# First attention by half blocks: normalisations moved to GpSimd, the softmax division moved behind the output projection

**Profiler page.** One profiled execution on the slowest core, in us unless ns is written; L12 is line 12 of the kernel. 1 busy time (PEld: TensorE's weight loads), 2 busy tenths in 40 slices (PEclk: granted clock), 3 DMA queues, 4 the chain that ended last, 5 costly groups with the idle time before them and its releaser, 6 DMA issues. The chain is left out here.

```text
span 2318.8 us, 47375 instructions
## 1 busy us (share of the span) xinstructions
PE 2124.5 (92%) x18132; PEld 1265.5 (55%) x18148; DVE 1401.2 (60%) x3866; ACT 1094.3 (47%) x1779; POOL 723.6 (31%) x1413
## 2 busy tenths in 40 slices
PE   6786999999997999997999969999969999899998
PEld 4533777777774444443666644444436666444443
DVE  6965566676665555553888847777648888221211
ACT  3422455555553444442577743333327777432322
POOL 2233344444442001012577630010145765210100
PEclk9998999999999999998899989999979999999999
DMA  2001000000000000002433300000033333000000
GB/s 64 1 7 52 3 3 3 3 3 3 3 3 15 1 0 1 0 1 68 119 105 103 104 15 0 1 1 1 0 106 102 107 98 87 1 5 9 5 9 9
DMA packets 56034, 70.85 MB, mean 31 GB/s; under 512 B 8258, under 2 KB 43682, under 8 KB 55298
## 3 DMA queue, kind: packets, MB, share of 16 engines
q1 hardware_dynamic: 54834, 66.55, 10.1%
q0 software_dynamic: 976, 1.28, 0.3%
HBM read 52.88 MB, written 14.68 MB: 29 GB/s over the span
## 5 line engine op out<-in xcount | busy, mean ns | idle before, releaser
L1294 DVE TENSOR_REDUCE L3a_neg_max<-L3a_R 128x4 f32<-128x1024 f32 x128 | 154.6, 1219 | 34.0 <-PE L3a_R L1098 33.3
L1294 DVE TENSOR_REDUCE L2a_neg_max<-L2a_R 128x4 f32<-128x1024 f32 x128 | 154.6, 1219 | 33.0 <-PE L2a_R L1098 32.4
L379 PE MATMUL L1f_Y<-L1f_hidden,ffn_weights 128*128 128x512 f32 x320 | 162.2, 596 | 1.1 <-ACT L1f_cwT L599 1.1
L445 ACT ACTIVATE L2f_activated<-L2f_G,zero 128x512 f32<-128x512 f32 (+1 forms) x104 | 71.4, 687 | 188.4 <-PE L2f_C L370 145.0
L503 DVE TENSOR_TENSOR L1f_hidden<-L1f_C,L1f_activated 128x512 f32<-128x512 f32 x128 | 88.5, 691 | 117.8 <-ACT L1f_activated L445 116.9
L445 ACT ACTIVATE L1f_activated<-L1f_G,ffn_weights 128x512 f32<-128x512 f32 x128 | 87.9, 687 | 143.8 <-PE L1f_C L370 143.4
L1185 ACT ACTIVATE L2a_expT<-L2a_R,zero 128x1024 f32<-128x1024 f32 x128 | 139.9, 1111 | 32.0 <-PE L2a_R L1110 31.8
L1185 ACT ACTIVATE L3a_expT<-L3a_R,zero 128x1024 f32<-128x1024 f32 x128 | 139.9, 1111 | 31.8 <-PE L3a_R L1110 31.5
L495 DVE SCALAR_TENSOR_TENSOR L3f_hidden<-L3f_U,ffn_weights,L3f_activated 128x512 f32<-128x512 f32 x32 | 23.8, 746 | 214.1 <-ACT L3f_activated L445 214.1
L363 PE MATMUL L1f_G<-L1f_xnT,ffn_weights 128*128 128x512 f32 x280 | 143.1, 596 | 0.0
L1518 PE MATMUL L1a_G<-L1a_3R_R_and_4z_u,L1a_R_and_u 64*64 64x72 f32 x3072 | 120.6, 226 | 18.0 <-DVE L1a_3R_R_and_4z_u L1772 14.0
(11 more groups left out here) (489 smaller groups left out, 4852.8 us busy)
## 6 DMA issues: line engine op xcount, KB each, us to landing
L2a_q_stack<-L2a_scratch SPq DMA_DIRECT2D x32, 288.0 KB
L2a_k_stack<-L2a_scratch SPq DMA_DIRECT2D x96, 96.0 KB
L3a_q_stack<-L3a_scratch SPq DMA_DIRECT2D x32, 288.0 KB
L3a_k_stack<-L3a_scratch SPq DMA_DIRECT2D x96, 96.0 KB
L2a_scratch<-L2a_parts SPq DMA_DIRECT2D x32, 192.0 KB, 3.5
L3a_scratch<-L3a_parts SPq DMA_DIRECT2D x32, 192.0 KB, 3.5
ffn_weights<-in_L1f_w SPq DMA_DIRECT2D x2, 1024.0 KB, 6.7
ffn_weights<-in_L3f_h SPq DMA_DIRECT2D x2, 1024.0 KB, 8.0
```

What stands on the lines that cost most here:

```text
L379: ins = pe.matmul(Y[:, :], w, hid[0:items[k].rows, items[k].buffer, :], start=j == 0, stop=j == len(down) - 1 and not more)
L445: eng.activation(out, gate_bank(s, k)[0:it.rows, :], it.func, bias=core.zero[0:it.rows, :] if it.bias is None else it.bias, scale=1.0 if i ...
L1294: dve.tensor_reduce(nmax[:, n % 2, c // 4, c % 2, at:at + 4], src, AX.X, ALU.max, negate=True)\
```

**Timings so far.**

- median of three runs: 2326.3 us (2322.47 to 2328.78)
- the profiled execution's own time: 2320.64 us
- its span: 2318.8 us
- TensorE busy: 2124.5 us, 92%
- VectorE busy: 1401.2 us, 60%
- ScalarE busy: 1094.3 us, 47%
- GpSimd busy: 723.6 us, 31%
- mean granted TensorE clock: 0.964 of full

**Computes.**

```python
Q, K, V = x @ wq + bq, x @ wk + bk, x @ wv + bv
scores = einsum('bqk,bsk->bqs', Q, K) / scale
scores = where(col <= row + 1, -1e9, scores)
attn = softmax(scores, axis=-1)
out = einsum('bqs,bsk->bqk', attn, V)
return out @ wo + bo
```

**Change tried.** It does six things, all in the first stage and in the loading of x.

- GpSimd does `pre_normalise` for blocks 2 to 8 and `post_normalise` for blocks 0 to 5. VectorE keeps blocks 0 and 1 of the first and 6 and 7 of the second.
- The multiplication of the probabilities by the reciprocal sums is gone. One reciprocal per block (`invert`) remains, and `scale_and_bias` multiplies each tile of the result by it and adds the bias in one instruction per tile, four instead of one `add_bias`.
- TensorE, ScalarE and VectorE interleave the two halves of a block: while one half's scores are in the softmax, TensorE works on the other half and on the projections of later blocks. One semaphore `proj_full` becomes three.
- x is prepared three blocks ahead and not two. GpSimd's loop is `prepare(n + 3)`, then `finish(n - 1)`.
- The row sums and their reciprocals get two buffers. The result `y` keeps one.
- x is loaded by three transfers with a semaphore each: 4, 4 and 24 tiles.

```diff
-        if isinstance(n, int) and n < 2 and self.stage.first:
-            dve.wait_ge(self.core.x_loaded, 16 * n + 16)
+        if isinstance(n, int) and n < 3 and self.stage.first:
+            dve.wait_ge(self.core.x_loaded[n], 16)
...
 # TensorE
                 def body(n, s, first, last):
+                    prob_transpose(n, 0)
                     if not first:
                         result(n - 1)
-                    pre_transpose(n + 1, 1 - s)
                     if not last:
-                        project(n + 1, 1 - s)
+                        pre_transpose(n + 2)
+                        values(n + 1)
+                    outputs(n, 0)
+                    if not last:
+                        scores_of(n + 1, 0)
+                    prob_transpose(n, 1)
+                    if n + 2 < count:
+                        queries_keys(n + 2)
+                    outputs(n, 1)
+                    if not last:
+                        scores_of(n + 1, 1)
...
 # VectorE
-                def probabilities(n, b):
-                    dve.wait_ge(exp_done, 2 * n + b + 1)
-                    dve.reciprocal(inv[:, b, :], total[:, b, :]).then_inc(inv_done, 1)
-                    dve.wait_ge(inv_done, 2 * n + b + 1)
-                    for h in range(2):
-                        ins = dve.tensor_scalar(prob[:, b, h, :], prob[:, b, h, :], inv[:, b, h:h + 1], None, ALU.mult)
-                    ins.then_inc(p_done, 1)
+                def invert(n):
+                    dve.wait_ge(exp_done, 2 * n + 2)
+                    dve.reciprocal(inv[:, n % 2, :, :], total[:, n % 2, :, :]).then_inc(inv_done, 1)
+                def scale_and_bias(n):
                     dve.wait_ge(y_full, n + 1)
+                    dve.wait_ge(inv_done, n + 1)
                     wait(dve, norms.yn_done, n)
+                    for t in range(tiles):
+                        ins = dve.scalar_tensor_tensor(y[:, t, :], by_tile(Y)[:, t, :], inv[:, n % 2, t // 2, t % 2:t % 2 + 1],
+                                                       w["L0a_bo"][:, :], ALU.mult, ALU.add)
+                    ins.then_inc(y_scaled, 1)
+                    norms.post_statistics(dve, n, n % 2, y, y_scaled)
+                    if n >= count - 2:
+                        norms.post_normalise(dve, n, n % 2, y)
...
                 def body(n, s, first, last):
+                    if n + 3 <= count:
+                        statistics(n + 3)
+                    if not last:
+                        copy_v(n + 1)
+                        scores_of(n + 1, 0)
+                    invert(n)
                     if not first:
+                        scale_and_bias(n - 1)
                     if not last:
+                        scores_of(n + 1, 1)
...
 # GpSimd
+                def prepare(n):
+                    norms.pre_rstd(pool, n, n % 2)
+                    if n >= 2:
+                        pool.wait_ge(xn_transposed, n - 1)
+                        norms.pre_normalise(pool, n, n % 2, None)
+                def finish(n):
+                    norms.post_rstd(pool, n, n % 2)
+                    if n < count - 2:
+                        norms.post_normalise(pool, n, n % 2, y)
+                    norms.add_to_x(pool, n, n % 2)
                 def body(n, s, first, last):
+                    if n + 3 <= count:
+                        prepare(n + 3)
                     if not first:
+                        finish(n - 1)
```

More of the change, by code:

```diff
@@ L799, in project, with scores_of @@
                                         start=True, stop=True)
-                    ins.then_inc(proj_full, 1)
+                    ins.then_inc(v_full, 1)
+                def scores_of(n, b):
+                    pe.wait_ge(q_done, n + 1)
+                    pe.wait_ge(k_done, n + 1)
+                    wait(pe, pT_done, 2 * n + b - 1)
+                    for h in range(2):
+                        at = b * SEQ + h * 128
+                        ins = pe.matmul(by_half(S[b])[:, h, :], qT[:, n % 2, at:at + 128],
+                                        kT[:, n % 2, b * SEQ:b * SEQ + SEQ], start=True, stop=True)
+                    ins.then_inc(s_full, 1)
@@ new lines, in prob_transpose, with outputs @@
+                def prob_transpose(n, b):
+                    pe.wait_ge(exp_done, 2 * n + b + 1)
+                    for k in range(2):
+                        for h in range(2):
+                            ins = pe.transpose(S[b][:, k * SEQ + h * 128:k * SEQ + h * 128 + 128],
+                                               prob[:, b, h, k * 128:k * 128 + 128], core.ident[:, :])
+                    ins.then_inc(pt_full, 1)
+                def outputs(n, b):
+                    pe.wait_ge(pT_done, 2 * n + b + 1)
+                    if b == 0:
+                        pe.wait_ge(v_done, n + 1)
+                        wait(pe, oT_done, n)
+                    for k in range(2):
+                        ins = pe.matmul(by_half(O)[:, b, :], v[:, n % 2, 2 * b + k, :], probT[:, b, k, :],
+                                        start=k == 0, stop=k == 1)
+                    ins.then_inc(o_full, 1)
@@ L810, in body @@
                 def body(n, s, first, last):
[L811 to L815, removed]
-                        for h in range(2):
-                            at = b * SEQ + h * 128
-                            ins = pe.matmul(by_half(S[b])[:, h, :], qT[:, s, at:at + 128],
-                                            kT[:, s, b * SEQ:b * SEQ + SEQ], start=True, stop=True)
-                        ins.then_inc(s_full, 1)
+                    prob_transpose(n, 0)
@@ L847, in _ @@
+                values(0)
+                pre_transpose(1)
+                for b in range(2):
+                    scores_of(0, b)
+                queries_keys(1)
                 blocks(pe, count, body)
@@ L948, in _ @@
                 for n in range(2):
-                    norms.pre_statistics(dve, n, n)
-                    norms.pre_normalise(dve, n, n, xn_transposed)
+                    statistics(n)
+                    norms.pre_normalise(dve, n, n, None)
+                statistics(2)
                 for signal, c in core.loaded(name):
                     dve.wait_ge(signal, c)
-                copy_v(0, 0)
+                copy_v(0)
+                for b in range(2):
+                    scores_of(0, b)
```

152 lines of the change are left out of this document (67 added, 85 removed).

**Outcome.** Faster: a run takes 0.61% less time than it did.

The changed kernel takes 2311.1 us (median of 5 runs, 2307.66 to 2314.83) against 2324.6 us for the kernel before (5 runs, 2322.27 to 2328.78): a ratio of 0.9939 with a 95% interval of 0.9927 to 0.9951, so 13.5 us faster. The forecast was 2311.6 us. The profiled span is 2306.5 us, before 2318.8.

A forecast was written before the change was run, and what follows sets the result against it. VectorE bounds the old 12.56 us block; the bound moves to GpSimd at 10.5, 10.8 with port meetings, ending the first attention at 110.8 instead of 125.5. So 2326.3 - 14.7 = 2311.6 us, range 2302 to 2320.

The forecast's parts named there:

- VectorE and TensorE: Busy time per first-attention block after the change: VectorE 8.2 us (7.7 to 8.9), TensorE 9.4 us.
- The scaling with its reciprocal: VectorE's reciprocal and four 128x128 scale-and-bias instructions out of PSUM: 1.2 us a block, taken between 0.7 and 1.9.
- a round: GpSimd's work per block: one preparation of x, 4.55 us, and one finish of the result, 5.91, together 10.46 us.
- Start: First attention's opening: x in three pieces, TensorE's first scores at 19.3 us, GpSimd full from 42.8, finish 5 from 95.0.
- The small piece of x: Second block's x, in its own transfer, should land by 12.3 us; if no sooner than before, everything shifts some 2.5 us.
- the bound moves to GpSimd: First attention's steady block: GpSimd sets the pace at 10.5 us, 10.8 with port meetings, not VectorE's 8.2 or TensorE's 9.4.
- TensorE waiting for the transposition of x on GpSimd: Sign the forecast is right: in the steady block TensorE's transposition waits for x that GpSimd prepares; no size given.
- a path of 9.0 from a prepared x to the next finish: Way through TensorE, ScalarE and VectorE, 9.0 us against GpSimd's 10.5, so GpSimd is not kept waiting, by 1.5 us.
- VectorE scores, exponentials, transposition, output, next scores: Rival: in the new order this chain is as long as the old block, 12.5 us stays; 2326 us, chance 0.10.
- Below, nothing, if both additions fall beside the powers: Lower bound of GpSimd's port cost from VectorE's two mask additions a block: nothing; upper bound 1.4 us.
- 0.3 us in each of 4.5 blocks: Port cost taken on GpSimd in the steady blocks: one meeting with a VectorE mask addition per block, 0.3 us.
- GpSimd not the bound: Rival: GpSimd's eight instructions cost 0.28 us each as on VectorE, TensorE's 9.4 us sets the block; 2305 us, chance 0.05.

The follow-up runs named there:

- e1_port: Changed kernel, but VectorE's mask addition reads its second input from PSUM instead of SBUF, mask not applied: 2308.14 us, ratio 0.9925 to the kernel before.
- e7_oneload: Changed kernel, but x loaded in two transfers as before the change: 2311.63 us, ratio 0.9952 to the kernel before.
- e3_light: Changed kernel, but GpSimd normalises only one tile of four of the result in blocks 2 to 5: 2308.82 us, ratio 0.993 to the kernel before.
- e10_again: The changed kernel measured and profiled once more, nothing altered: 2310.06 us, ratio 0.9945 to the kernel before.
- e2_order: Changed kernel, but ScalarE copies the first half's transposed probabilities ahead of the second half's exponentials: 2309.48 us, ratio 0.9932 to the kernel before.
- e9_all: Changed kernel with ScalarE's earlier copy of probabilities, and VectorE normalising all results while GpSimd normalises only x: 2301.99 us, ratio 0.9909 to the kernel before.
- e8_more: Changed kernel, but GpSimd normalises one more 128x128 tile, into an unread buffer, in blocks 0 to 5: 2318.2 us, ratio 0.9978 to the kernel before.

**Why the prediction held, and which step of it did not.**

The time came out (2311.1 for 2311.6), and so did most terms. That it is right to half a microsecond is luck: a saving of 14.7 us was taken off the 2326.3 of three runs, and 13.5 us came off the 2324.6 of five.

- **VectorE and TensorE.** VectorE is busy for 8.10 us a block, 8.2 forecast; TensorE for 8.8, 9.4 forecast, and neither of these sets the block. The scaling with its reciprocal takes 1.21 us start to start (61.58 to 62.79), 1.2 taken between the bounds of 0.7 and 1.9.
- **GpSimd.** 797 ns for one normalisation, as in the later stage. Without meetings a round takes 10.45 us in e1_port, 10.46 forecast. Its stream from finish 0 to the end of finish 4 has no gap and takes 50.2 us (43.63 to 93.79), 49.1 forecast.
- **Start.** First scores at 20.06 (19.3 forecast), finish 0 at 43.63 (42.8), finish 5 at 95.87 (95.0). The small piece of x did land in time, and e7_oneload shows what it is worth.
- **The step that failed: "the bound moves to GpSimd", and with it "TensorE waiting for the transposition of x on GpSimd".** The bound moved to a loop of 10.27 us through all three other engines (e3_light: with three tiles taken from GpSimd, no block gets below it). I had counted the other side as VectorE's busy 8.2 and TensorE's 9.4, and as a path of 9.0 from a prepared x to the next finish. That path measures 74.55 - 64.54 = 10.0 (end of the normalisation of x to the end of the statistics), as the transposition stands behind the result's product for 0.93 us. And none of these is the loop from VectorE's first scores round to its next ones. I had named its members in a rival ("VectorE scores, exponentials, transposition, output, next scores") and gave it 12.5 us and a chance of 0.10, without adding it up. With the prediction's own terms it was to be had: two times the scores 4.1, scaling 1.2 and statistics 1.2, a copy 0.6, output 0.9, scores to VectorE 1.1, and the two exponentials, which take 1.0, together 10.1. The number was right since two bounds lie 0.2 us apart, and that is luck too. The forecast wait was there once, behind GpSimd's last preparation, after its lag had grown over four rounds, and in e10_again not at all:

```profile
87.47 0.66 PE L787 MATMUL L0a_T<-ident,L0a_x_normed 128*128 128x128 f32 x4 [0.39 <-POOL L0a_x_normed L188]
```

- **The ports.** "Below, nothing, if both additions fall beside the powers" holds only where the power has begun first. It had in five meetings of the changed kernel, both additions of block 3 (49.98 and 54.42) among them, and neither side was lengthened. The power at 64.78 began 0.09 us behind an addition and took 1.49 us. A small addition that began during one took 0.65 us for 0.20.

```profile
49.77 1.03 POOL L179 TENSOR_TENSOR L0a_pre_rstd<-L0a_pre_rstd,minus_half 128x4 f32<-128x4 f32 x1
49.98 0.69 DVE L953 TENSOR_TENSOR L0a_scores<-L0a_scores,attention_weights 128x512 f32<-128x512 f32 x1
...
64.69 0.69 DVE L953 TENSOR_TENSOR L0a_scores<-L0a_scores,attention_weights 128x512 f32<-128x512 f32 x1
64.78 1.49 POOL L209 TENSOR_TENSOR L0a_post_rstd<-L0a_post_rstd,minus_half 128x4 f32<-128x4 f32 x1
```

  The size was right, though not the place: 0.3 us in each of 4.5 blocks, 1.35 us, forecast on GpSimd; e1_port gives 1.15 over six blocks, and it is VectorE's longer additions that lie in the loop. Once the loop is shorter, the price on GpSimd shows: 11.2 us a round in e2_order for 10.46. The Trainium skill (SBUF — State Buffer, "Who interferes with whom") has a VectorE instruction with two SBUF inputs contend with a GpSimd one that reads SBUF, and one with a single SBUF input, outside the two-port modes, not. For the mask's addition the traces agree: 769 ns on the mean with two, 687 with one (e1_port). The full block for the whole instruction, which the prediction named with it, stands on the same page of the Trainium skill under "SBUF: two separate sides". The row at 49.98 does not agree with it: that addition ran its 0.69 us wholly inside a power that had begun first. That a normalisation of VectorE did not disturb the power said nothing of a power that begins behind an addition, and from it I had drawn the lower bound.
- **The forecast case "GpSimd not the bound"** (0.05, 2305) is in a way what happened, but with another bound than TensorE's 9.4, and so with another time.

The Trainium skill (GPSIMD Engine Reference, "4.1 Engine selection") puts elementwise work on VectorE. The runs bear it out for half of the move: e9_all, with the result's normalisation back on VectorE and ScalarE's better order, is 8.1 us faster than the change. Against e2_order, which has that order too, the six blocks are 6.0 us shorter (61.53, 55.55). No run makes this move with the old order.

**What to carry to other kernels.**

Before a new order is costed by each engine's busy time, walk every closed loop once: from an engine's instruction through the others back to its next one, with what stands ahead on each queue. A copy queued behind exponentials that it has nothing to do with put 10.27 us where no engine was busy for more than 9.8. And when two bounds lie together, an experiment that relieves one shows little (0.6 and 0.9 us here, 4.9 for both); relieve both, or load one (e8_more), before work is called free or dear.

**What the runs showed of the hardware.**

- A GpSimd instruction on 128x4 that began during a VectorE addition with two inputs in SBUF was stretched, 1.03 to 1.49 us and 0.20 to 0.65. A power that began ahead of the addition was not, and left the addition at 0.69 (five times in the changed kernel). VectorE's addition was stretched from 0.69 to between 0.82 and 1.17 in five of sixteen, all begun beside GpSimd's normalisations of x or its additions to x (0.90 at 70.52, 1.17 at 81.22). With one input in PSUM neither happens in sixteen (e1_port).
- At the end of the stage, where TensorE works little, its granted clock went from full speed (2.4 GHz) to half (1.2 GHz), sooner in one execution than in another of the same kernel. These are its output products of block 7 in the changed kernel's profiles, the first:

```profile
101.73 1.13 PE L829 MATMUL L0a_O<-L0a_probT,L0a_v 128*128 128x256 f32 x4 [0.69 <-ACT L0a_probT L904]
```

and the second (e10_again):

```profile
102.56 2.07 PE L829 MATMUL L0a_O<-L0a_probT,L0a_v 128*128 128x256 f32 x4 [0.69 <-ACT L0a_probT L904]
```

With it goes the 2 us by which the tails differ, as much as some of the edits here are worth.
